# A two-layer graph network on one core: where the index copies of the edge pass stand, and which queues load the rows of the far part

### What does this kernel compute?

```python
# h = relu(layernorm(x)), edge_features [E, 64]
msg_in = jnp.concatenate([h[src], h[dst], edge_features], axis=-1)      # [E, 320]
m = jax.nn.gelu(msg_in @ W1 + b1, approximate=False) @ W2 + b2          # 320 -> 256 -> 128
msum = jax.ops.segment_sum(m, dst, num_segments=N)
cnt = jax.ops.segment_sum(jnp.ones((E,)), dst, num_segments=N)
agg = msum / jnp.maximum(cnt, 1.0)[:, None]
upd = jax.nn.gelu(jnp.concatenate([h, agg], -1) @ U1 + b3, approximate=False) @ U2 + b4
out = x + layernorm(upd + h) * gamma + beta
```

### What was edited?

In the dense edge pass, the copies of groups 0 and 1 are made ahead of the loop, and in the loop the copy of group g+2 stands where that of group g stood; it waits for the gathers of group g-2, which read the same buffer. `idx_t` gets two more groups, set to zero, for the copies beyond the last one. In the far part SyncE issues the row transfers of steps 0 and 1 of a group and ScalarE's queue those of steps 2 and 3; `load_rows` takes the engine and the steps. The main part calls it with all four steps on SyncE, as before.

```diff
-        idx_t = sb("idx_t", [P, NQ, 4, 2], I32)
+        idx_t = sb("idx_t", [P, NQ + 2, 4, 2], I32)
...
+                    nc.vector.memset(idx_t[:, NQ:NQ + 2, :, :], 0)
...
                     @block.vector
                     def _(dve):
+                        for g in range(2):
+                            nc.vector.tensor_copy(idx5[g][:, :, :], idx_t[:, g, :, :]).then_inc(m_idx, 1)
                         dve.wait_ge(m_w, 176)
 
                         def emit(i, q, live):
-                            g, _, turn = before(i, q, 0, 4)
+                            g, _, _ = before(i, q, 0, 4)
...
                             if live(0):
-                                past(dve, m_got[q], 128 * (turn - 1))
-                                nc.vector.tensor_copy(idx5[q][:, :, :],
-                                                      idx_t[:, bass.ds(g, 1), :, :].rearrange("p o j k -> p (o j) k")).then_inc(m_idx, 1)
+                                q_next = (q + 2) % 4
+                                if live(2):
+                                    _, _, turn2 = before(i, q, 2, 4)
+                                    dve.wait_ge(m_got[q_next], 128 * turn2)
+                                nc.vector.tensor_copy(idx5[q_next][:, :, :],
+                                                      idx_t[:, bass.ds(g + 2, 1), :, :].rearrange("p o j k -> p (o j) k")).then_inc(m_idx, 1)
...
-                        def load_rows(sp, i, q):
+                        def load_rows(eng, kind, i, q, ks):
                             g, _, _ = before(i, q, 0, 4)
                             _, starts = nc.values_load_multi_w_load_instructions(
-                                ctl[0:1, 0, bass.ds(K * g + step0, K)], engines=[mybir.EngineType.SP], min_val=0, max_val=E)
-                            held(sp, u_agg, g - 3)
-                            for k in range(K):
-                                sp.dma_start(rows[q][:, k, :], m_rows[bass.ds(starts[k], P), :]).then_inc(u_rows[q], 16)
+                                ctl[0:1, 0, bass.ds(K * g + (step0 + ks[0]), len(ks))], engines=[kind], min_val=0, max_val=E)
+                            held(eng, u_agg, g - 3)
+                            for k, start in zip(ks, starts):
+                                eng.dma_start(rows[q][:, k, :], m_rows[bass.ds(start, P), :]).then_inc(u_rows[q], 16)
...
                                     if live(0):
-                                        load_rows(sp, i, q)
+                                        load_rows(sp, mybir.EngineType.SP, i, q, (0, 1))
...
+                            @block.scalar
+                            def _(act):
+                                def emit(i, q, live):
+                                    if live(0):
+                                        load_rows(act, mybir.EngineType.Activation, i, q, (2, 3))
+                                pipelined(act, emit, trip(act), 2, 4)
...
-                                        load_rows(sp, i, q)
+                                        load_rows(sp, mybir.EngineType.SP, i, q, range(K))
```

More of the change, by code:

```diff
@@ L625, in _ @@
                         dve.wait_ge(t_idx, k + 1)
-                        nc.vector.tensor_copy(idx_t[:, :, :, k].rearrange("p c t -> p t c"), psI[k][:, :, 0:NQ]).then_inc(t_kept, 1)
+                        nc.vector.tensor_copy(idx_t[:, 0:NQ, :, k].rearrange("p c t -> p t c"), psI[k][:, :, 0:NQ]).then_inc(t_kept, 1)
                     dve.wait_ge(t_row, 1)
```

### What did one profiled run look like?

One profiled execution on the slowest core, in us unless ns is written; L12 is line 12 of the kernel. 1 busy time (PEld: TensorE's weight loads), 2 busy tenths in 40 slices (PEclk: granted clock), 3 DMA queues, 4 the chain that ended last, 5 costly groups with the idle time before them and its releaser, 6 DMA issues. The chain is left out here.

```text
span 3968.4 us, 62077 instructions
## 1 busy us (share of the span) xinstructions
PE 2232.3 (56%) x10815; PEld 1522.7 (38%) x10816; DVE 1691.5 (43%) x6541; ACT 923.2 (23%) x2068; POOL 1977.3 (50%) x2100
## 2 busy tenths in 40 slices
PE   1554100000001766655777777777777449999997
PEld 1454100000001665542444444344444336666665
DVE  6566422221224857881111111111111445777786
ACT  0666200000000024441111111111111004445444
POOL 0000377775773023446565556655554005777777
PEclk6989655555555589997888888888888559999999
DMA  1555566665665689992222222222222335666664
GB/s 33 150 152 153 144 157 159 156 156 98 136 135 112 180 242 290 298 283 74 72 73 67 72 72 71 73 72 72 72 70 65 115 113 173 191 194 195 192 194 156
DMA packets 791652, 543.72 MB, mean 137 GB/s; under 512 B 146700, under 2 KB 728148, under 8 KB 791578
## 3 DMA queue, kind: packets, MB, share of 16 engines
q1 hardware_dynamic: 619546, 285.42, 26.4%
q0 software_dynamic: 78144, 203.60, 18.2%
q10 hardware_dynamic: 93888, 53.95, 5.9%
HBM read 352.93 MB, written 189.75 MB: 137 GB/s over the span
## 5 line engine op out<-in xcount | busy, mean ns | idle before, releaser
L1332 POOL DMA_INDIRECT got<-h,idx x784 | 745.1, 950 | 506.3 <-DVE idx L1402 270.1
L917 POOL DMA_INDIRECT rowsm<-h_proj,idxkm x392 | 375.5, 958 | 499.6 <-DMA idxkm<-in_srcdst 381.7
L1088 PE MATMUL psAf<-rows4f,ohf 128*128 128x128 f32 x352 | 88.3, 431 | 862.9 <-DMA rows4f<-edge_proj 831.6
L1088 PEld LDWEIGHTS psAf<-rows4f,ohf 128*128 128x128 f32 x352 | 76.3, 320 | 874.9 <-DVE ohf L1055 838.3
L1413 DVE TENSOR_TENSOR mb<-psM,b2B 128x512 f32<-128x512 f32 x98 | 67.8, 692 | 709.9 <-PE psM L1368 709.9
L1351 PE MATMUL psT<-ident,got 128*128 128x128 f32 x784 | 147.4, 350 | 325.4 <-DMA got<-h,idx 325.4
L1389 ACT ACTIVATE G<-psH,b1c 128x512 f32<-128x512 f32 x196 | 134.7, 687 | 560.2 <-PE psH L1362 560.2
L1150 PE MATMUL psAm<-rows4m,ohm 128*128 128x128 f32 x784 | 170.0, 301 | 147.0 <-issue 108.3
L1360 PE MATMUL psH<-gT,W1s 128*128 128x512 f32 x392 | 251.0, 727 | 0.0
L1351 PEld LDWEIGHTS psT<-ident,got 128*128 128x128 f32 x784 | 121.1, 182 | 336.2 <-issue 168.5
L1574 POOL TENSOR_TENSOR h<-hb,b4B 128x512 f32<-128x512 f32 x98 | 123.0, 1255 | 248.7 <-DMA hb<-h 248.7
(11 more groups left out here) (224 smaller groups left out, 4759.8 us busy)
## 6 DMA issues: line engine op xcount, KB each, us to landing
h_proj<-pj SPq DMA_DIRECT2D x98, 260.0 KB
xb<-in_x SPq DMA_DIRECT2D x98, 256.0 KB, 3.5
sdm<-s_dst ACTq DMA_DIRECT2D x56, 448.0 KB, 3.8
edge_proj<-rowsm SPq DMA_DIRECT2D x56, 448.0 KB, 3.2
rows4m<-edge_proj SPq DMA_DIRECT2D x98, 256.0 KB
x<-in_x SPq DMA_DIRECT2D x98, 256.0 KB, 4.6
x1b<-xo POOLq DMA_DIRECT2D x98, 256.0 KB
h<-ho POOLq DMA_DIRECT2D x98, 256.0 KB, 3.8
```

What stands on the lines that cost most here:

```text
L917: nc.gpsimd.indirect_dma_start(out=rows[q][:, k, :], out_offset=None, in_=h_proj[:, :], in_offset=bass.IndirectOffsetOnAxis(ap=idxk[q][:, ...
L1088: ins = nc.tensor.matmul(psA[q][:, k, :], oh[q][:, k, :], rows[q][:, k, :], start=True, stop=True)
L1332: nc.gpsimd.indirect_dma_start(out=got[q][:, c, j, :], out_offset=None, in_=h1[:, :], in_offset=bass.IndirectOffsetOnAxis(ap=idx5[q][:, j, ...
```

### How fast was the old version?

| | us |
|---|---|
| median of 2 runs | 3970.97 (3964.15 to 3977.78) |
| the profiled execution | 3970.21 |
| its span | 3968.4 |
| PE busy | 2232.3 (56%) |
| POOL busy | 1977.3 (50%) |
| DVE busy | 1691.5 (43%) |
| ACT busy | 923.2 (23%) |

### What happened to the run time?

The kernel now needs 7.5% less time.

| | before | after |
|---|---|---|
| median of 2 runs, us | 3970.97 (3964.15 to 3977.78) | 3671.64 (3670.38 to 3672.91) |
| ratio, 95% interval | | 0.9246 [0.9177, 0.9316] |
| span of the profiled execution, us | 3968.4 | 3671.1 |
| first gather of the dense edge pass to first matmul of the far part | 1273.1 | 1028.7 |
| first matmul of the far part to first sum of the main part | 206.6 | 154.4 |

The stretches are differences of start times, taken from each tile's instructions. After, the gathers (`got`), the far part's matmuls (`psA6f`) and the main part's (`psA6m`) read as follows: count, min/median/max in ns, first and last start.

The account below looks back on a forecast made before the run. The prediction took GpSimd's gathers, held by DVE's index copy, to pace the dense edge pass, and SyncE's queue to limit the far part. It summed 3971 - 250 - 60 = 3661 us, between 3620 and 3735.

Parts of the forecast that it names:

- Step 1: Dense edge pass: with the copy two groups ahead, GpSimd runs through at 10.0 us a group, 980 us against about 1250; 250 us counted.
- Step 2: Dense edge pass: the four-deep got buffer is the only other hold, and TensorE, needing 8.8 us a group, follows GpSimd.
- The strongest way to no gain: Dense edge pass: landed gathers set TensorE's turn, pace stays 12.6 us, about 3915 us total; chance of within 2%: 0.04.
- Step 3: Dense edge pass: shorter gaps between TensorE's groups should keep its clock up; no separate size given.
- 980 us against about 1250: Dense edge pass: GpSimd's predicted time, 98 groups at 8 x 1.25 = 10.0 us, beside its time before the change.
- Step 4: Far part: two transfers and two loads on each queue, SyncE's gap halved by estimate; 1.4 x 44 = 60 us counted.
- 1.4 us a group: Far part: predicted saving for each of 44 groups, which took about 4.6 us each before; 60 us in all.
- DVE's 2.9 us: Far part: DVE's 1.78 + 0.69 us plus gaps for a group, said to lie just under SyncE's need of about 3.1.
- the case in which only the far part pays: Dense edge pass stays at 12.6 us a group, waiting for got buffers; time about 3915 us; chance of within 2%: 0.04.

### Why was the prediction right, and where a term was off?

The forecast was 3661 us, between 3620 and 3735; the change took 3671.64 us.

**The main cause.** In the kernel before, GpSimd's gathers of a group waited for an index copy that stood behind older groups' work in DVE's order, and that work waited for TensorE. With the copies moved alone, the kernel took 3710.1 us against 3961.56 of the kernel before on the same chip, and GpSimd's idle time behind the copy went from 270.1 us to 1.0. The stretch from the first gather to the first matmul of the far part shrank from 1273.1 us to 1029.3 with that edit alone, and to 1028.7 with the whole change.

**Step 1, "GpSimd paces the dense pass, at 10.0 us a group once the copy is out of the way; 250 us".** Right: a group took 10.2 us and the stretch lost 244.4. The wait was a loop: the eight gathers of group g feed TensorE's pass g, whose last matmuls belong to g-2; DVE finishes g-2 and only then copies the indices of g+2. The loop took 25.1 us for two groups, 12.6 each. A copy k groups earlier lets the same loop span 2+k groups: 25.1 / 3 = 8.4 us for k = 1, less than the 10.2 us that GpSimd needs. With the copy one group ahead the kernel took 3658.1 us and the stretch 1028.4 us, as with two. The second group of distance buys nothing here.

**Step 2, "the only other hold is the got buffer, and TensorE's 8.8 us follow".** Right for TensorE, and the buffer never held. The strongest way to no gain that the prediction named was that GpSimd's hole moves to a wait for free got buffers and a group stays at 12.6 us; GpSimd's wait for them went from 2.9 us to none, and a group took 10.2. With two of the eight gathers of a group left out, the group fell to 8.6 us and TensorE was busy 300.00 of 300 us; with all eight it is busy 692 of 800 us. The 8.6 us also say how much a faster gather could still bring. Once TensorE sets the pace, the nearer hold is the copy again and not the buffer: with six gathers GpSimd stood 119.1 us behind it and 0.3 for a buffer, at no cost.

**Step 3, "shorter gaps keep TensorE's clock up".** Right. From 1900 to 2700 us the granted clock was 0.86 of full speed before and 1.00 after, 2.4 GHz throughout. Before, eight transposes behind a gap of 5.89 us took 1.96 us; after, behind a gap of 1.21 us, they took 1.09. But GpSimd had no other idle time in these 800 us than the 0.30 between two gathers (608.9 us busy, 191.4 idle), so a faster TensorE only waits longer: the clock is a consequence here, not the gain.

**Terms that the sum did not have.** "980 us against about 1250" differ by 270; the prediction counted 250 and gave no reason for the other 20. From first to last start the gathers took 1240.3 us before and 997.1 after, 243.2 less, so both figures were off, by 10 and by 17 us, and the unexplained 20 made up for most of that: the nearness of 250 to 244 is in part luck. Of the 17 us, 14.4 are gathers that got longer (745.1 us busy before, 759.5 after). A gather that starts while DVE is in the middle of mo (its scaling by the inverse counts) ends only 0.81 to 0.82 us after mo does. After, 82 of the 784 gathers met that and took up to 1.43 us instead of 0.94; before, 24 did. The prediction also had no term for the start: of the 270.1 us before, 10.1 stood ahead of the very first gather, where DVE's copy waited for the weights; the two copies ahead of that wait cut it to 0.7 us. Only 2.1 us of this show in the time, because the work ahead of the dense pass ended 7.4 us later in the profiled execution after.

**Step 4, "the far part: 60 us, since SyncE issues two transfers less and its gap of 2.1 us halves".** The direction and the limit were right (after, SyncE's queue waited for another engine only 0.9 us in 140), the gap was mis-sized, and the sum did not follow its own terms. The stretch went from 206.6 to 154.4 us, 52 us, and to 153.4 with the transfers split over two queues and nothing else changed. SyncE's two transfers less saved 1.89 - 0.86 = 1.03 us a group. The gap between a store's issue and the next row transfers (the 2.1 us hold also the 0.35 between a group's row transfers and its store) hardly moved: 1.8 us before (2.5 to 2.6 at the loop's turn), 1.5 to 1.7 after (2.3 there), beyond the first 30 us of the part. It is what the prediction took it for, the load of the starts, and its parts moved against each other. Inside the loop the work on the starts fell from 1.02 us for four to 0.51 for two, but the one read of the table that comes first grew from 0.30 to 0.66 us in the mean; some 0.48 us of other steps stayed. So 1.03 + 0.51 - 0.36 = 1.2 us a group, x 44 = 52 us. Why the read took longer stays open: it did in the three kernels with split transfers in which it was read (medians 0.69 to 0.70), and not in the kernel that moved only the copies (0.30).

The prediction's 1.4 us a group was near this in part by luck. Halves of 1.89 and 2.1 with the store's 0.41 give 2.4 us for SyncE, not the 3.1 that it states; then DVE's 2.9 us would have been the limit and 1.7 x 44 = 75 us the gain. From its 3.1 it would be 1.5 a group.

The Trainium skill, page "Trainium Kernel Development and Optimization", section Key Constraints, says that issuing from several engines at once only saves the sequencer's issue time, since all queues share the same DMA engines. The trace agrees in that all 1.2 us saved are time of SyncE's queue, but only 1.03 of them are issue; the rest is the net of the loads.

**The sum.** Spans: 244.4 us in the dense stretch, 52.2 in the far part, 1.4 lost in the rest of the program behind it, 2.1 saved ahead of the first gather: 297.3 us, which is 3968.4 - 3671.1. The forecast's 310 us had 250 and 60 for the two parts; the change brought 299 by the medians. (The forecast's time for the case in which only the far part pays, 3915 us, should be 3971 - 60 = 3911.)

### What carries over to other kernels?

When one engine hands small inputs (indices, addresses) to another out of a long in-order program, follow the loop once around: count its time, divide by the number of groups that pass in it, and compare with the busy time of the slowest member. If the quotient is the larger, the hand-over has to be made earlier in the order; how much earlier follows from the same division (here one group was enough: 25.1 / 3 < 10.2), and more brings nothing. When a queue's time for a group is transfers plus a gap, list what the queue does in the gap before scaling it: here the part that goes with the number of transfers halved, and the one read of the table took twice as long.

### What did the runs show of the hardware that was not expected?

**What lengthens a gather on GpSimd.** In the dense edge pass a gather took 0.94 us, but for the first two and for those that started while DVE was in the middle of an operation that reads two tensors in SBUF. mo is such an operation (mb times the inverse counts). After, it had run for 0.07 us or more at the start of 82 of the 784 gathers, with 0.15 us or more to go; each of them ended 0.81 to 0.82 us after mo did, whatever the overlap, and took 1.18 us in the mean, up to 1.43. One gather, at whose start mo had run for 0.004 us, took 0.94. In the timeline after that is shown above, mo runs from 2406.56 to 2407.25, and the gather that starts at 2406.77 takes 1.30 us, to 2408.07.

The index copy, 0.16 us long, starts 0.61 us after mo and overlaps the same gathers, so it could be taken for the cause. The first layer has gathers with no such copy near them, under a DVE operation that reads `iota_f` and `sdm`, both in SBUF (timeline after):

```profile
515.19 0.35 DVE L947 SCALAR_TENSOR_TENSOR jnksm<-iota_f,dloc,sdm 128x128 f32<-128x128 f32 x1
515.29 1.06 POOL L918 DMA_INDIRECT rowsm<-h_proj,idxkm  x1 [0.30 <-issue]
```

This gather ends 0.81 us after the operation as well. In 76 gathers of the first layer (rows of the kernel after) it was 0.81 to 0.85 us. Where such an operation had run for less than 0.09 us when the gather started (24 gathers) the gather took its 0.94 to 0.96 us. DVE's gT copy, which reads PSUM, was running in the same way at the start of 75 gathers of the dense pass, and mb, which has one input in PSUM, at that of 19: all took 0.94 to 0.96 us. The copy is thus not needed for the effect. With six gathers a group mo met the start of only 2 of the 588 gathers, and their mean was 945 ns:

```profile
L1333 POOL DMA_INDIRECT got<-h,idx x588 | 555.6, 945 | 271.6 <-issue 151.5
```

The Trainium skill, page "SBUF — State Buffer", section Who interferes with whom, says that a DVE instruction with two SBUF inputs contends with a GpSimd instruction that reads SBUF. These rows agree, as a gather reads its indices from SBUF; an operation that moved mo away from the gathers' starts was not tried.

**What a queue's table read costs.** SyncE's read of the starts took 0.30 us (median) for four starts when SyncE alone loaded them, and 0.69 to 0.70 us for two when ScalarE's queue loaded the other two. The longer time shows also where ScalarE's read did not fall into SyncE's (0.71 us at 2943.15), so it is not simply two reads at the same moment.
